# Copying the token sums to the output from two queues inside the routed stage

**Profiler page.** One profiled execution on the slowest core, in us unless ns is written; L12 is line 12 of the kernel. 1 busy time (PEld: TensorE's weight loads), 2 busy tenths in 40 slices (PEclk: granted clock), 3 DMA queues, 4 the chain that ended last, 5 costly groups with the idle time before them and its releaser, 6 DMA issues. The chain is left out here.

```text
span 2798.1 us, 50887 instructions
## 1 busy us (share of the span) xinstructions
PE 2432.1 (87%) x9260; PEld 1407.7 (50%) x9261; DVE 1812.6 (65%) x7101; ACT 1265.5 (45%) x4253; POOL 983.0 (35%) x1273
## 2 busy tenths in 40 slices
PE   4997999839992797999948997798799999999995
PEld 2554555425551464555524554787455555555552
DVE  4887999959998555999987998758222222222221
ACT  1006999928885001999947886630000000000000
POOL 0104666537771101666626775210021111211110
PEclk9999999969996899999978998899899999999997
DMA  4006888638883002888857886212642462244223
GB/s 151 21 29 212 267 265 266 221 109 305 305 302 104 29 29 98 264 263 265 263 163 263 305 305 214 68 62 76 218 126 54 128 206 45 49 133 126 45 46 77
DMA packets 137625, 452.84 MB, mean 162 GB/s; under 512 B 20849, under 2 KB 44818, under 8 KB 137470
## 3 DMA queue, kind: packets, MB, share of 16 engines
q0 software_dynamic: 69664, 328.90, 37.2%
q1 hardware_dynamic: 67890, 123.14, 13.5%
HBM read 417.66 MB, written 38.30 MB: 163 GB/s over the span
## 5 line engine op out<-in xcount | busy, mean ns | idle before, releaser
L949 POOL DMA_INDIRECT lg_hse<-hs_table,src_columns x368 | 354.4, 963 | 446.0 <-POOLq L806 302.7
L1047 PE MATMUL lg_ps<-hd_parts,lg_ohT 128*128 x2208 | 437.8, 329 | 49.5 <-ACT lg_ohT L1095 27.3
L1147 DVE CUSTOM_DVE_ANT_0 lg_tt<-lg_tt,lg_arow 128x96 f32<-128x96 f32 x2208 | 408.7, 246 | 0.0
L1047 PEld LDWEIGHTS lg_ps<-hd_parts,lg_ohT 128*128 128x128 bf16 x2208 | 208.8, 97 | 308.3 <-issue 189.1
L2442 ACT ACTIVATE h<-h 128x512 f32<-128x512 f32 x46 | 28.9, 629 | 706.9 <-DVE h L2477 706.9
L1051 PE MATMUL lg_ps<-lg_hse,ident 128*128 128x388 f32 x736 | 300.7, 490 | 0.0
L2363 PE MATMUL routed_psG<-expert_weights,h 128*128 x552 | 251.3, 606 | 11.9 <-issue 11.9
L1312 PE MATMUL ag_ps<-ag_msg,ag_oh 128*128 128x388 f32 x736 | 242.9, 494 | 11.8 <-ACT ag_msg L1327 11.8
L1312 PE MATMUL ag_ps<-expert_weights 128*128 128x388 f32 x736 | 242.7, 493 | 11.6 <-DVE expert_weights L1354 11.6
L2398 PE MATMUL routed_psY<-expert_weights,h 128*128 x736 | 246.8, 489 | 2.5 <-DVE h L2491 2.5
L2363 PE MATMUL routed_psU<-expert_weights,h 128*128 x552 | 244.5, 592 | 0.0
(11 more groups left out here) (399 smaller groups left out, 3948.0 us busy)
## 6 DMA issues: line engine op xcount, KB each, us to landing
lg_dstrow<-sorted_dst SPq DMA_DIRECT2D x184, 128.0 KB, 4.9
expert_weights<-in_L_ffn_Wu_dram SPq DMA_DIRECT2D x9, 1536.0 KB
expert_weights<-in_L_ffn_Wg_dram SPq DMA_DIRECT2D x9, 1536.0 KB
expert_weights<-in_L_ffn_Wd_dram SPq DMA_DIRECT2D x9, 1536.0 KB
hs_table<-proj_row SPq DMA_DIRECT2D x20, 388.0 KB, 2.3
lg_hse<-hs_table,src_columns POOLq DMA_INDIRECT x368, 5.2
Wd<-in_L_gnn_Wdst_dram SPq DMA_DIRECT2D x2, 2304.0 KB, 8.7
Ws<-in_L_gnn_Wsrc_dram SPq DMA_DIRECT2D x2, 2304.0 KB, 14.1
```

The source lines that it names most:

```text
L949: self.pool.indirect_dma_start(self.hse[:, k, j, :], None, self.K.hs_tab, bass.IndirectOffsetOnAxis(ap=self.K.srccol[:, 2 * n + j:2 * n + ...
L1047: last = pe.matmul(ps[q][j][:, a, 0:HW], ohT[:, k % ONEHOT_SLOTS, j * P:(j + 1) * P], K.hdp[:, bass.ds(b, 1), part_, a * HW:(a + 1) * HW], ...
L1147: last = dve.tensor_tensor_reduce(out=t4[:, x // HH, cols], in0=t4[:, x // HH, cols], in1=arow[:, x // HH % 2, cols], scale=1.0, scalar=0. ...
```

**Starting point.**

| what | us |
|---|---|
| time, median of 3 runs (2797.89 to 2798.87) | 2798.31 |
| the profiled execution's own time | 2799.86 |
| span of the profiled execution | 2798.1 |
| TensorE busy in the span | 2432.1 (87%) |
| VectorE, ScalarE, GpSimd busy | 1812.6, 1265.5, 983.0 |

**Computes.**

```python
x = x + gnn(layernorm(x), src, dst, ...)       # 1250 x 768 float32, two GATv2 layers
t = layernorm(x)
# mixture of experts: 16 experts, 4 for each token, and one shared expert
up = silu(einsum('td,edh->teh', t, Wu) + bu)
gt = einsum('td,edh->teh', t, Wg) + bg
act = up * gt * w_full[:, :, None]             # w_full: routing weight, 0 where not chosen
y = einsum('teh,ehd->td', act, Wd) + w_full @ bd
y = y + (silu(t @ sWu + sbu) * (t @ sWg + sbg)) @ sWd + sbd
return x + y                                   # 1250 x 768 float32, 3.84 MB
```

**Patch.** The stage `hand_out` is gone. Inside the routed block, GpSimd raises a new semaphore, `all_added`, behind its two last waits; SyncE and ScalarE wait for it at the ends of their own programs, and each issues the copy of one half of the 1,250 rows and waits for its landing. The copy was described as 320 rows of 12,000 bytes; each half is now 320 rows of 6,000 bytes.

```diff
-def routed_experts(nc, K, A):
+def routed_experts(nc, K, A, out):
...
+        all_added, out_written = sem("all_added"), [sem(f"out_written{i}") for i in range(2)]
...
+        def hand_out(eng, i):
+
+            rows = (slice(0, N // 2), slice(N // 2, N))[i]
+            eng.wait_ge(all_added, 1)
+            eng.dma_start(out[rows, :].rearrange("n d -> (n d)").rearrange("(a b) -> a b", b=1500),
+                          K.acc_tab[rows, :].rearrange("n d -> (n d)").rearrange("(a b) -> a b", b=1500))\
+               .then_inc(out_written[i], 16)
+            eng.wait_ge(out_written[i], 16)
+
         @block.sync
...
             with sp.Fori(1, TM) as n:
                 load_next_run(n)
+            hand_out(sp, 0)
...
             for k in range(2):
                 pool.wait_ge(y_out[k], 16 * turn + 16)
                 pool.nop(nofuse=True)
+            pool.sem_inc(all_added, 1)
...
             in_pairs(act, first, step, last)
+            hand_out(act, 1)
...
-def hand_out(nc, K, out):
...
-        @block.sync
-        def _(sp):
-            sp.dma_start(out.rearrange("n d -> (n d)").rearrange("(a b) -> a b", a=320),
-                         K.acc_tab[0:N, :].rearrange("n d -> (n d)").rearrange("(a b) -> a b", a=320))\
-              .then_inc(out_written, 16)
-            sp.wait_ge(out_written, 16)
...
-        routed_experts(nc, K, A)
-        hand_out(nc, K, out)
+        routed_experts(nc, K, A, out)
```

More of the change, by code:

```diff
@@ L2521, in _ @@
             in_pairs(dve, first, step, last)
-def hand_out(nc, K, out):
-    with ExitStack() as ctx:
-        out_written = ctx.enter_context(stage_semaphore(nc, "out_written"))
-        block = ctx.enter_context(nc.Block())
-        @block.sync
-        def _(sp):
-            sp.dma_start(out.rearrange("n d -> (n d)").rearrange("(a b) -> a b", a=320),
-                         K.acc_tab[0:N, :].rearrange("n d -> (n d)").rearrange("(a b) -> a b", a=320))\
-              .then_inc(out_written, 16)
-            sp.wait_ge(out_written, 16)
 def ffn_tables(nc, K, ctx):
```

**Predicted.** The end, with no compute engine busy, was taken as a chain: scatter 5.7 us, gap 4.95 us, copy 13.6 us. Sum: 2798.3 - 4.5 (gap) - 0.5 (copy) = 2793.3 us, range 2791.6 to 2796.0.

**After the run.** The kernel needs nearly the same time, 0.16% less.

The changed kernel takes 2795.46 us (median of 20 runs) beside 2799.89 us for the kernel before in the runs of the same chips (20; the first three of them are those of the table above, with 2798.31). The ratio is 0.9984 with a 95% interval from 0.9977 to 0.9991: 4.5 us gained, between 2.5 and 6.4. The medians differ by 4.4 us. One execution of each kernel was far slower (5385.39 us before, and 4272.30 us after, that one at a granted clock of 0.591 instead of 0.94): they are among the 20, but the ratio and its interval leave them out.

What follows compares the result with a forecast made beforehand.

Steps and rivals of the forecast that it cites:

- The place of the gain: Behind the last expert's work, between the last scatter's landing and the output copy's issue: about 4.5 of 4.95 us removed.
- What fills the gap: Between scatter landing and copy issue, 4.95 us: GpSimd's two waits, the routed block's end where engines meet, SyncE's new block.
- What stays of the gap: Between scatter landing and copy issue after the change: GpSimd's wake, the increment and the waiter's issue, 0.4 us.
- The copy: Output copy at the kernel's end, split over two queues: 0.5 us gained, between 1.5 gained and 2 lost.
- The copy's 13.6 us: Output copy from issue to landing: 10.7 us of transfer (41.2% of 26.1 us), 2.9 us of start and completion.
- That the second queue could not halve the copy: Output copy: the engines are nearly full during the 10.7 us of transfer, so a second queue cannot halve anything.
- The way to a slower time: Output copy: finer rows on two queues double the 10.7 us transfer, giving 2804.5 us; slower by over 0.2% gets 0.04.

**Why the prediction was right in sum, and where it missed.**

The main cause: between the landing of the last scatter and the issue of the output copy stood a drain of GpSimd, 4,317 ns long, at the end of the routed block. (A DRAIN is an instruction that the end of a block puts on every engine, ahead of their meeting.) The change doesn't remove it; it lets the copy be issued without waiting for it, and the drain then ends some 10 us before the copy does. With a drain put back in front of the release, and all else as changed, the kernel took 2800.93 us beside 2800.57 before, ratio 1.0001 with an interval from 0.9991 to 1.0010: no gain could be told any more, and the copy was again issued 10.14 us behind the scatter's issue instead of 5.86.

- **The place of the gain**, the 4.95 us in which nothing moves between the scatter's landing and the copy's issue: right. The prediction had 2793.3 us with a range from 2791.6 to 2796.0; the time is 2795.46. As a gain it forecast 5.0 us, and the ratio of 0.9984 gives 4.5 (2.5 to 6.4), within 0.2%, as it held likeliest. The kernel before itself came out at 2799.89 us in these runs instead of 2798.31, which makes 1.6 of the 2.2 us between forecast and time.
- **What fills the gap**: the prediction spoke of two waits, the meeting of the engines and the start of a block, and didn't say which of these lasts. It was one instruction, GpSimd's drain ahead of the meeting, with 4.32 of the 4.95 us; the two waits were over at the landing, and the meeting and the new block took some 0.6 us. The view of the waits leads away from it, since for the end of SyncE's wait it names TensorE, whose own drain had ended at 2764.2 + 6.26 = 2770.5 us; the drain that ended last, at 2779.2 + 4.32 = 2783.5, was GpSimd's. The row of the kernel before, where L2245 is the line of the routed block:

```profile
SPq L2245 <- PEq L2245: 233.0, 1, 233.0
```

- **What stays of the gap**, put at 0.4 us for waking, increment and issue: 0.06 us measured. The increment has no row of its own line in the trace: SyncE's wait in the changed kernel is put down to L2342, the line behind GpSimd's last wait, and SyncE had stood at it for 228.5 us. So some 4.9 us were saved there instead of 4.5.

```profile
SPq L2278 <- POOLq L2342: 228.5, 1, 228.5
```

- **The copy**, put at 0.5 us shorter with a spread from 1.5 shorter to 2 longer: this is the term that missed, in its sign, though within its spread. It landed 14.1 us behind its issue instead of 13.6. That isn't shown to be the price of the two queues: a whole copy by one queue took 13.9 us in two other kernels, and copies by two queues took 13.8 and 14.3 us in two more. The copy takes 13.6 to 14.3 us in these six traces, and one trace of each kernel can't tell one queue from two. Against the forecast the gap gave 0.4 us more and the copy 1.0 us less. So the two misses cancel only in part: the two traces, counted from the scatter's issue, differ by 4.3 us where 5.0 was forecast (the scatter itself took 0.1 us longer after the change), and that the sum came out as near as 4.5 owes something to luck.
- **The copy's 13.6 us** were split into 10.7 us of transfer and 2.9 of start and completion. The 10.7 is misread: the share of 41.2% is one of a window of 27 us and not of 26.1, which makes 11.1 us and leaves 2.5. It changes neither the forecast nor the argument, since no term of the sum goes by it; the time with the transfer doubled would have been 2804.9 us instead of 2804.5.
- **That the second queue could not halve the copy**, since the engines are nearly full: borne out. With the copy issued inside the routed stage, one queue gave 2795.92 us (ratio 0.9983) and two gave 0.9984; with the copy left in a stage of its own, two queues gave 1.0002. The two queues' shares, 20.5% and 19.8%, add up to what one queue had in a window of the same length, 40.4% with the whole copy issued by SyncE inside the stage; that is 11.3 us of the 16 engines' time either way. The Trainium skill says in "DMA: Bandwidth & Descriptors", section "Issuing engines are not separate DMA queues", that transfers started by several engines end up on the same 16 DMA engines, and that starting them from several saves only issue time. The trace agrees as to the engines; no issue time was saved here, since the issue took 0.63 us for the whole copy and 0.63 us for each half.
- **The way to a slower time**, that rows of 6,000 bytes double the transfer: it didn't come; the split copies took 13.8 to 14.3 us beside 13.6 before.

One thing isn't settled: what GpSimd's drain does in 4.3 us. Put ahead of GpSimd's two last waits for the scatters, while the last of them was in flight, it lasted 9.68 us, until 3.8 us behind the scatter's landing. A kernel without the scatter, or with another number of scatters, wasn't tried; the rows at the end of this document show only which other blocks have a long drain.

**What to carry to other kernels.**

Where a stage ends in DMAs that GpSimd issued, look at the DRAIN rows of the block's line, and at which engine's drain ends last: where it is GpSimd's, let what comes next and depends only on the data be released by a semaphore inside the stage, to an engine already waiting there, and not by the end of the block. Splitting the copy over two queues bought nothing here, where its packets filled the DMA engines for some 11 of its 14 us. And read an effect of a few microseconds from the last common event of both traces (here the issue of the last scatter), since that event itself came 1.6 us apart in the traces before and after, and up to 3.4 us apart over the traces of all six kernels.

**What the runs showed of the hardware.**

GpSimd's drain behind scatters that had already landed took 4,317 ns in five of the six kernels' traces, the same to the nanosecond whether a copy was in flight beside it or not; a second drain right behind one took 0.19 us. In the sixth, where it was put ahead of the waits for the last scatters, it took 9,683 ns.

In the kernel before, some blocks of the earlier stages end in longer ones still: here at L962, L1272 and L2199 (the block of the stage ahead of the routed one). L1163 is the block of a stage in which GpSimd issues no DMA and only sets memory to zero; its drain takes 0.05 us. The rows of GpSimd, and of VectorE beside it for two of the blocks:

```profile
L962 DVEq DRAIN  x2: 1097/1098/1099, 557.6 to 1432.0; - x2
L962 POOLq DRAIN  x2: 7027/7032/7036, 558.7 to 1433.1; - x2
...
L1163 POOLq DRAIN  x2: 41/48/55, 572.8 to 1447.2; - x2
...
L1272 POOLq DRAIN  x2: 11828/11984/12140, 839.1 to 1713.0; - x2
...
L1272 DVEq DRAIN  x2: 974/975/976, 854.5 to 1728.5; - x2
...
L2199 POOLq DRAIN  x1: 6851/6851/6851, 1976.6 to 1976.6; - x1
```

A long drain isn't a long wait everywhere. At L962 VectorE's ends at 558.7 and GpSimd's some 7 us later, and GpSimd's next instruction waits for it; at L1272 GpSimd's ends at about 851, but VectorE's only at 855.5, so it holds nothing up there. L962 also shows that the length isn't always a wait for a landing. GpSimd's last indirect DMA there is issued at 544.72, and the last four such DMAs land 5.0 us (median) after their issue, so it has landed some 9 us ahead of the drain; beside the drain GpSimd has only a sum of 0.22 us left.

```profile
544.72 0.95 POOL L949 DMA_INDIRECT lg_hse<-hs_table,src_columns  x1 [0.30 <-issue]
...
558.76 0.22 POOL L1015 TENSOR_TENSOR logits<-lg_part,lg_tt 128x16 f32<-128x16 f32 x1 [2.17 <-DVE lg_part L1147]
565.99 6.57 POOL L1197 MEMSET acc<- 128x7760 f32 x1 [7.01 <-POOLq L962]
```

Whether such drains can be taken off the path as well wasn't tried.
